# Attention of two layers: one stream of 64 units, 128-row query and key blocks, value bias folded away

## What was changed

Both layers go through one call and one block; unit 32 of the stream is unit 0 of layer b, and the pipeline runs on across the boundary. Weights of both layers have tiles of their own; layer b's are loaded at step -4 and prepared at step -2, in the banks of the scores. Queries and keys are three blocks of 128 rows, with their high and low halves double-buffered, and the stores to DRAM are four a half in place of three. The bias of the values is multiplied by the projection weights once and goes in as a further row of the projection, so values need only a copy, which ScalarE does in place of VectorE's addition. The sections at which evictions, projections, statistics and products stand are new.

```diff
-    NU = n_tok // unit_t
+    UL = n_tok // unit_t
+    NU = NL * UL
...
+        ROWS_AT, TURN_AT, VALUES_AT = (9, 11, 6), (3, 5), (1, 2)
+        PROJECT_AT = ((2, 2, 2), (4, 4, 4), (6, 6, 6), (9, 10, 10))
+        HIGH_PART_AT, VALUES_OUT_AT = (4, 6), (1, 2)
+        LOW_PART_AT, LOW_ROWS_AT, OUT_AT = (4, 7), (9, 11, 6), (3, 4, 7, 11)
+        MAXIMA_AT = (2, 8)
+        ROWS_FIRST, PART_FIRST, CONTEXT_FIRST, VALUES_FIRST = (1, 1, 0), (0, 1), (1, 1, 1, 1, 1, 1), (0, 0)
+        NEGATED_AT, RECIP_AT, STATS_AT, AGGREGATE_AT = 6, 4, (10, 0), 2
...
+            at = -5
+            for layer in range(NL):
+                first, last = layer * UL + (5 if layer == 0 else 3), (layer + 1) * UL - 6
+                for s in range(at, first):
+                    if between is not None:
+                        between(s)
+                    body(s, s % 2, kinds(s))
+                loops = (last - first + 1) // 2
+                with eng.Fori(0, loops) as i:
+                    body(2 * i + first, first % 2, dict.fromkeys(LAG, layer))
+                    body(2 * i + first + 1, (first + 1) % 2, dict.fromkeys(LAG, layer))
+                at = first + 2 * loops
...
+            def between(s):          # SyncE
+                if s == -4:
+                    load_weights(1)
...
+            def between(s):          # ScalarE, VectorE, TensorE
+                if s == -2:
+                    prepare(1)
...
-                (ql_s, 4 * u + 2 * which + 2),
+                (ql_s, QB * u + 2 + which),
...
-            def values(u, b, n):                                  # VectorE
-                for x in range(2):
-                    ins = dve.tensor_tensor(vp[b][:, 2 * n + x, :, 0:hd], v[:, x], bv16[:], ALU.add)
+            def values(u, b, n, layer):                           # ScalarE
+                act.copy(vp[b][:, 2 * n:2 * n + 2, :, 0:hd],
+                         misc[BANK[f"V{n}"]][0:half_t, 0:2 * dim].rearrange(order, x=2, h=heads)).then_inc(vp_s, 1)
...
-            def rows(bank, u, b, m):                              # TensorE
+            def rows(bank, u, b, m, layer):
-                cs = slice(m * rows_q, (m + 1) * rows_q)
-                products(pe, bank[0:rows_q, 0:unit_t],
+                cs = slice(m * 128, (m + 1) * 128)
+                products(pe, bank[:, 0:unit_t],
...
-    attention_phase(nc, "a", tokens, tokens, h1, ...)
-    attention_phase(nc, "b", h1, x2, x3, ...)
+    attention_phase(nc, [(tokens, tokens, h1, ...), (h1, x2, x3, ...)])
```

More of the change, by code:

```diff
@@ L67, in attention_phase @@
     GROUPS = HEADS // 4
-    twice = res is not src
-    SCALE_OPS = 6 if twice else 4
+    twice = [layer[1] is not layer[0] for layer in layers]
+    SCALE_OPS = [6 if t else 4 for t in twice]
+    assert NL == 2 and not twice[0] and twice[1]
     PT = 6
@@ L147, in attention_phase @@
         pr_ps = ps("pr", [128, 512])
-        w_in = sem("w_in")
+        w_in = [sem(f"w_in{i}") for i in range(NL)]
         consts = sem("consts")
-        w_t = sem("w_t")
-        w_f = sem("w_f")
-        w_ok = sem("w_ok")
+        w_t = [sem(f"w_t{i}") for i in range(NL)]
+        w_f = [sem(f"w_f{i}") for i in range(NL)]
+        w_ok = [sem(f"w_ok{i}") for i in range(NL)]
         b_ps = sem("b_ps")
+        set_s = sem("set_s")
+        p_ok = [sem(f"p_ok{i}") for i in range(NL)]
         x_in = sem("x_in")
@@ L209, in last_reader, with steps @@
             return None
-        def steps(eng, body):
+        def steps(body, eng, between=None):
             def kinds(s):
[L213 to L216, removed]
-                body(s, s % 2, kinds(s))
[L218 to L224, removed]
@@ new lines, in steps, with scale_ops, of_units @@
+            for s in range(at, NU + 3):
+                body(s, s % 2, kinds(s))
+        def scale_ops(u, layer):
+            return SCALE_OPS[layer] * (u - layer * UL) + SCALE_OPS[0] * layer * UL
+        def of_units(rows, u, layer):
+            return rows[layer][:, bass.ds((u - layer * UL) * 4, 4), :]
+        g_rows, r_rows, o_rows = [[layer[i].rearrange("(t p) d -> p t d", p=half_t) for layer in layers] for i in range(3)]
+        block = ctx.enter_context(nc.Block())
+        W_READY, G_READY, W_LOADS, BANKS = [], [], [], [misc, [st_ps[:, i, :] for i in range(2)]]
@@ L233, in halves @@
+        for *_, head_major, affine in layers:
+            W_READY.append(5 if affine is None else 6)
+            G_READY.append(W_READY[-1] if affine is None else W_READY[-1] + 2)
+            W_LOADS.append((18 if head_major else 3) + 2 + 2 + 1 + (2 * 3 if affine is not None else 0))
         def halves(rows):
@@ L262, in _, with load_weights @@
[L262 to L268, removed]
+            def load_weights(layer):
+                _, _, _, w_qkv, b_qkv, w_proj, b_proj, head_major, affine = layers[layer]
+                w_rows = w_qkv.rearrange("(r p) c -> p r c", p=rows_q)
+                if head_major:
+                    for r, part in enumerate(halves(w_qkv)):
+                        sp.dma_start(wraw[layer][:, r, 0:dim], part).then_inc(w_in[layer], 16)
+                        sp.dma_start(wraw[layer][:, r, dim:256], part[:, :, 128:dim]).then_inc(w_in[layer], 16)
+                    sp.dma_start(wraw[layer][:, 4:6, 0:dim], w_rows[:, 4:6]).then_inc(w_in[layer], 16)
+                    sp.dma_start(wraw[layer][:, 4:6, dim:256], w_rows[:, 4:6, 128:dim]).then_inc(w_in[layer], 16)
+                    b_rows = b_qkv[0:2 * dim].rearrange("(w h d) -> w d h", w=2, h=heads)
+                    for m in range(QB):
+                        at = m * 128
+                        while at < (m + 1) * 128:
+                            w, d, h = at // dim, at % dim // heads, at % heads
+                            whole = (min((m + 1) * 128, (w + 1) * dim) - at) // heads
+                            if h == 0 and whole > 0:
+                                part, n = b_rows[w, d:d + whole], whole * heads
+                            else:
+                                n = min((m + 1) * 128 - at, heads - h)
+                                part = b_rows[w, d:d + 1, h:h + n]
+                            sp.dma_start(bq[layer][at % 128:at % 128 + n, m:m + 1], part.unsqueeze(2),
+                                         allow_slow_non_contiguous=True).then_inc(w_in[layer], 16)
+                            at += n
+                else:
+                    sp.dma_start(wraw[layer][:, :, 0:dim], w_rows).then_inc(w_in[layer], 16)
+                    sp.dma_start(wraw[layer][:, :, dim:256], w_rows[:, :, 128:dim]).then_inc(w_in[layer], 16)
+                    sp.dma_start(bq[layer][:], b_qkv[0:2 * dim].rearrange("(m p) -> p m", p=128),
+                                 allow_slow_non_contiguous=True).then_inc(w_in[layer], 16)
+                sp.wait_ge(consts, 2)
+                for e in range(2):
+                    sp.dma_start(praw[layer][:, e, :, 0:hd],
+                                 w_proj[e * rows_q:(e + 1) * rows_q, :].rearrange("p (h d) -> p h d", h=heads)).then_inc(w_in[layer], 16)
+                    sp.dma_start(praw[layer][:, e, 0, hd + 2:hd + 3],
+                                 b_proj[e * rows_q:(e + 1) * rows_q].rearrange("(p o) -> p o", o=1)).then_inc(w_in[layer], 16)
+                bv_row = b_qkv[2 * dim:3 * dim]
+                sp.dma_start(bv[layer][:], bv_row.partition_broadcast(half_t)).then_inc(w_in[layer], 16)
+                if affine is not None:
+                    for col, vec in ((gcol, affine[0]), (bcol, affine[1])):
+                        v = vec.rearrange("(p o) -> p o", o=1)
+                        sp.dma_start(col[:, 0:1], v[0:128]).then_inc(w_in[layer], 16)
+                        for part in range(2):
+                            sp.dma_start(col[part * tail:(part + 1) * tail, 1:2], v[128:dim]).then_inc(w_in[layer], 16)
@@ L355, in place_maxima @@
                     sp.dma_start(qst[b][at:at + 1, :, a, 0:tok], mrow[j::2, a, :]).then_inc(ms_s[a], 16)
-            steps(sp, step)
+            steps(step, sp, between)
             sp.wait_ge(out_s, 16 * NU)
-            if twice:
-                sp.wait_ge(res_s, 16 * NU)
+            sp.wait_ge(res_s, 16 * UL)
         @block.gpsimd
         def _(pool):
-            pool.memset(praw[:], 0.0).then_inc(consts, 1)
+            for layer in range(NL):
+                pool.memset(praw[layer][:], 0.0).then_inc(consts, 1)
             pool.memset(ident[:], 0.0).then_inc(consts, 1)
@@ L421, in step @@
                         pool.tensor_tensor(cn[b][:, g, :], ctxs[b][:, g, :], rec[:, g, :], ALU.mult).then_inc(cn_s, 1)
-            steps(pool, step)
-            if spent is not None:
-                pool.sem_clear(spent)
+            steps(step, pool)
         @block.scalar
         def _(act):
[L429 to L432, removed]
-            else:
-                act.wait_ge(consts, 9)
-                for part in range(2):
```

(168 more changed lines are left out.)

257 lines of the change are left out of this document (100 added, 157 removed).

## The program it belongs to

```python
h = tok(x)                                   # 12544 tokens x 192
# layer a
h = h + attn(layernorm(h), w_qkv, b_qkv, w_proj, b_proj)     # heads as (d h)
# layer b, on r = layernorm(h)
z = ln(r, ln1_g, ln1_b)
q, k, v = split(z @ in_w.T + in_b)                           # heads as (h d)
scores = einsum('bqhd,bkhd->bhqk', q, k) / sqrt(16)
ctx = einsum('bhqk,bkhd->bqhd', softmax(scores), v)
r = r + ctx @ out_w.T + out_b
# then r + mlp(r), mixture of experts, and the outer residual
```

## Where the time went without the edit

| what | value |
|---|---|
| median of 3 runs | 3419.64 us |
| profiled execution, its own time | 3399.2 us |
| its span in the profile | 3397.1 us |
| mean granted TensorE clock | 0.947 |
| TensorE (PE) busy | 2937.5 us, 86% |
| VectorE (DVE) busy | 2411.5 us, 71% |
| ScalarE (ACT) busy | 1847.3 us, 54% |
| GpSimd (POOL) busy | 1484.6 us, 44% |

### One profiled run, no edit

How to read it: one execution, slowest core, us unless ns; L and a number is a source line. 1 busy time by engine, 2 the same in 40 slices (tenths; PEclk the granted TensorE clock), 3 DMA queues, 4 the chain that set the end, 5 groups by cost and what they waited for, 6 DMA issues and landing times. The chain is left out here.

```text
span 3397.1 us, 95399 instructions
## 1 busy us (share of the span) xinstructions
PE 2937.5 (86%) x31553; PEld 2228.6 (66%) x31553; DVE 2411.5 (71%) x5681; ACT 1847.3 (54%) x3603; POOL 1484.6 (44%) x2221
## 2 busy tenths in 40 slices
PE   4777589999999948999999995889884899999998
PEld 4777445655656534655655653888884788888887
DVE  4777578888888636888888873665554677777776
ACT  4666346666666614666666663666553444444443
POOL 3777522333323123444444421366667344444444
PEclk9999779999999967999999997999997899999999
DMA  5555245555655424565666654434333344444443
GB/s 132 143 143 143 51 108 136 147 141 139 152 138 142 117 66 122 143 157 154 160 152 153 162 127 105 121 124 124 120 117 107 78 67 65 67 68 66 66 67 47
DMA packets 512410, 393.94 MB, mean 116 GB/s; under 512 B 220362, under 2 KB 485612, under 8 KB 512108
## 3 DMA queue, kind: packets, MB, share of 16 engines
q1 hardware_dynamic: 472076, 338.78, 39.3%
q0 software_dynamic: 38496, 46.38, 7.9%
q10 hardware_dynamic: 1536, 4.82, 0.6%
HBM read 232.59 MB, written 155.42 MB: 114 GB/s over the span
## 5 line engine op out<-in xcount | busy, mean ns | idle before, releaser
L1451 POOL DMA_INDIRECT out_dram<-f_yo,f_idg x202 | 332.7, 1647 | 422.1 <-DVE f_yo L1785 388.5
L566 DVE TENSOR_REDUCE b_mx<-b_mxp 98x4 f32<-98x784 f32 x384 | 371.3, 967 | 137.2 <-PE b_mxp L705 133.0
L566 DVE TENSOR_REDUCE a_mx<-a_mxp 98x4 f32<-98x784 f32 x384 | 371.3, 967 | 133.9 <-PE a_mxp L705 129.3
L1525 ACT ACTIVATE f_hf<-f_bank,f_b1c 128x256 f32<-128x256 f32 x606 | 254.3, 473 | 237.1 <-PE f_bank L776 236.9
L465 ACT ACTIVATE a_pt<-a_st 98x784 f32<-98x784 f32 x384 | 315.1, 820 | 59.7 <-PE a_st L691 56.0
L465 ACT ACTIVATE b_pt<-b_st 98x784 f32<-98x784 f32 x384 | 315.1, 821 | 58.8 <-PE b_st L691 55.4
L1941 PE MATMUL f_bank<-f_w2h,f_hh 128*128 x1212 | 299.7, 247 | 20.1 <-DVE f_hl L1769 19.4
L1942 PE MATMUL f_bank<-f_w2h,f_hl 128*128 x1212 | 298.2, 246 | 0.0
L1943 PE MATMUL f_bank<-f_w2l,f_hh 128*128 x1212 | 298.1, 246 | 0.0
L421 POOL TENSOR_TENSOR a_cn<-a_ctxs,a_rec 128x392 f32<-128x392 f32 x96 | 95.2, 1020 | 322.3 <-DMA a_rec<-a_recip 322.3
L776 PE MATMUL f_bank<-f_el,f_w1h 128*128 128x256 f16 x1212 | 232.3, 274 | 0.0
(11 more groups left out here) (372 smaller groups left out, 9025.7 us busy)
## 6 DMA issues: line engine op xcount, KB each, us to landing
t_rows<-in_x_dram SPq DMA_DIRECT2D x84, 392.0 KB, 5.8
f_xg<-f_listed SPq DMA_DIRECT2D x101, 264.0 KB
a_qk<-a_qkh SPq DMA_DIRECT2D x128, 147.0 KB, 3.0
a_rec<-a_recip SPq DMA_DIRECT2D x128, 147.0 KB, 3.5
b_qk<-b_qkh SPq DMA_DIRECT2D x128, 147.0 KB, 3.0
b_rec<-b_recip SPq DMA_DIRECT2D x128, 147.0 KB, 3.5
a_qst<-a_qk SPq DMA_DIRECT2D x128, 110.2 KB, 3.0
a_kst<-a_qk SPq DMA_DIRECT2D x128, 110.2 KB, 3.1
```

The source lines that it names most:

```text
L566: dve.tensor_reduce(mx[:, a, :, 2 * p:2 * p + 2].rearrange("p q j -> p j q"), mx_ps[0:half_t, :, 0:unit_t].rearrange("p j (q t) -> p j q t ...
L1451: pool.indirect_dma_start(out, bass.IndirectOffsetOnAxis(ap=idg[i % 3][:, t:t + 1], axis=0), yo[i % 3][:, t, :], None, compute_op=ALU.add) ...
L1525: act.activation(hf[pair][:, c % 2, :], p1[q % 2][:, (c % 2) * T:(c % 2) * T + T], ACT.Gelu, bias=b1c[:, bass.ds(e, 1), c], scale=1.0 / WS ...
```

## Measured

New time over old: 0.9664, so faster.

The changed kernel takes 3301.83 us (median of 10 runs, 3277.28 to 3339.36) beside 3402.79 us for the kernel before (10 runs, 3383.58 to 3445.23): a ratio of 0.9664, 95% interval 0.9613 to 0.9715, or 3.4% faster, some 114 us. Some executions fall into a slower state, with a lower granted clock and up to 2% longer: the ratios leave them out, the medians do not, and the profiles of two experiments (the seam put back, the broadcasts moved) are of such executions, so that only their attention stage is read. Differences between kernels are taken from the ratios. The profiled execution took 3274.89 us, its span is 3273.2 us, its mean granted clock 0.959.

A forecast was written before the change was run, and what follows sets the result against it. TensorE was taken to set the pace in both layers, busy 570.89 of 600 us in layer a's middle stretch. 3420 - 78 (seam) - 70 (pace) gave about 3272 us, range 3215 to 3335 us.

The forecast's parts named there:

- the seam: Between layers a and b: pause in row maxima of some 103 us vanishes, less 25 us for longer first fill, leaving 78 us.
- the pace: Each unit, queries and keys: 15 products instead of 20, with the new order, take 1.1 us off, 64 times: 70 us.
- the order: New order within each unit: closes a little of TensorE's 1.15 us idle, counted within the 1.1 us a unit.
- The row quoted for it: Profile row for one 392-column product on TensorE: 329 ns as recorded, 247 ns of busy time each.
- the lower price: Five query and key products cost 0.8 to 1.1 us a unit of TensorE, since records overlap.
- The part on ScalarE and the order: Each unit: VectorE loses four 345 ns additions and one eviction, ScalarE gains two copies for one eviction; neither is full.
- the way to the other side: ScalarE's copies and moved sections starve TensorE, 128 us; preparation fills the ramp, 60 us; about 3505 us; slower at 0.03.

## Looking back

### Why the prediction was right in its direction and too large in its gain

The forecast was 3272 us, 148 us under the median then known; the measured ratio is worth 114 us. The seam came out as reasoned. The shorter unit came too, at half its size, but not from the products that were to pay for it: there the direction was luck.

The main cause of the gain is the seam, and that step held. Row maxima, twelve to each unit of two images, paused for 105.9 us between the two calls while the first layer drained and the second loaded, prepared and refilled; in one stream they never pause. With the two calls put back alone, the new units staying as they are, the pause is 104.5 us and the kernel 2.0% slower than the changed one, about 68 us of the 114. The second layer's weights now lengthen the first fill, with 29 loads between the first two loads of tokens: the first maxima come 22.5 us later, where 25 us was estimated. Predicted net 78 us; the traces show 83, the runs 68 with some 25 us of uncertainty.

The step that failed is the pace, 15 products a unit for queries and keys in place of 20: "five cost 0.8 to 1.1 us a unit of the bounding engine", times 64, with a little from the order, 70 us. The units gave 34.4 us from first to last maximum. TensorE's work did shrink as forecast, from 22.34 to 21.46 us a unit in steady stretches of layer b. (The row quoted for it, 247 ns a product, gives 1.24 us for five; the lower price was a judgement, and 0.88 us bears it out.) What failed is that this work bounds the unit. With five products a unit put back, TensorE was busy for 527.57 instead of 507.92 of 540 us and the unit did not grow (22.66 beside 22.82 us; all maxima 1458.7 beside 1459.6 us; ratio 0.9636 beside 0.9664). So the fewer products gave none of the 34.4 us that these runs can tell; what did is the rest of the change, three blocks in place of four, the copies on ScalarE and the new order, which no run took apart. TensorE's busy share of 95% had been read as a bound, and it left room. The Trainium skill, in "Perfetto Trace Analysis", section "Identifying the Most-Contended Engine", says that TensorE's matmul busy share is no good measure of the distance to its limit; here the runs agree in so far as shares of 94% and 98% stood beside nearly the same unit, 22.82 and 22.66 us.

In its place the unit is ended by two late transfers. SyncE's one queue issues the key stores, the reciprocal broadcasts, the maxima and the key loads in a row, 7.7 us from the eviction of the third block of queries and keys to the last issue, and TensorE waits for the maxima and the keys at the head of nearly every step, 25.0 of the 32.1 us that it idles in 540. With that block and the turned tokens ahead of it made a section earlier, those waits fall to nearly nothing, the unit to 22.19 us, and the maxima take 1415.4 us instead of 1459.6: 44 us that the changed kernel leaves. Putting only the block earlier moved the wait to the bank (ratio 0.9673, unchanged); putting the broadcasts last moved it to the projections (0.9881).

The part on ScalarE and the order was half seen. That the new order would be "closing a little of TensorE's 1.15 us idle a unit" was the whole hope set on the sections, and a starved TensorE was the way to the other side. TensorE's idle time in fact grew, from 1.19 to 1.36 us, but with the five products put back it is 0.52: with equal work, the change closes over half of it. And the starved TensorE is real: with the section numbers of before and everything else new, TensorE waits for exponentials, the granted clock is 0.93 in place of 1.00, the unit is 25.3 us and the kernel 1.0% slower than before the change. So the change needs its new order; that this is because the value copies moved to ScalarE fits the waits but is not shown. How much the blocks, the copies and the order give each on its own was not measured: the old four blocks in the new order, and the copies back on VectorE, were not tried.

### What to carry to other kernels

Merging two like phases into one pipelined stream is worth the measured pause between their inner loops less what moves into the first fill (here 105.9 less 22.5 us), and both can be read from one line's first and last starts. Before removed work on a busy engine is counted as time, ask which transfer or buffer will release the next step once that engine arrives earlier; a queue that issues stores and the loads that depend on them, with other issues between, is a likely one. To test whether an engine's work sets the pace, do part of it twice and see whether the time moves. Section numbers are part of a change that moves work between engines: with the old ones this change loses 1.0%.

### What the runs showed that was not expected

Adding five 392-column products a unit, 320 in the whole kernel, cost nothing measurable, and TensorE went to 527.57 of 540 us busy without a longer unit. Issuing on SyncE has a length of its own: the four key stores took 0.46 to 0.64 us each to issue, the four broadcasts 1.73 us together. The Trainium skill ("Trainium Kernel Development and Optimization", section "Key Constraints") says that issuing from several engines saves only the sequencer's issue time. Here 6.9 of the 7.7 us between the third block's eviction and the last issue are such time, but no run issued from a second engine. With the old sections the granted clock averaged 0.93 in a stretch where it is 1.00 with the new ones; TensorE idled 2.2 us a unit there beside 1.4 us, and its same products took 23.12 us a unit beside 21.46.
